# Router logits: four turning banks and a lead of two pairs of tiles

## The diff under test

There are four banks for the turns and four buffers of normalised x in place of two each, and turns and normalisations run two pairs ahead in place of one. The waits for a free bank and a free buffer move with the number of banks; the order of the other work is as before.

```diff
+    BANKS = 4
+    AHEAD = 2
-        xhat = [ph.sb(f"xhat{j}", [P, G, D]) for j in range(2)]
+        xhat = [ph.sb(f"xhat{j}", [P, G, D]) for j in range(BANKS)]
-        turn_ps = [ph.ps() for j in range(2)]
+        turn_ps = [ph.ps() for j in range(BANKS)]
...
                 def turn(g):
                     pe.wait_ge(s["xhat_done"], g + G)
                     ge(pe, s["xhat_second"], g)
-                    ge(pe, s["low"], g - 1)
+                    ge(pe, s["low"], g - BANKS + 1)
...
-                turn(0)
+                for g in range(AHEAD):
+                    turn(g)
                 for g in range(NG):
-                    if g + 1 < NG:
-                        turn(g + 1)
+                    if g + AHEAD < NG:
+                        turn(g + AHEAD)
                     multiply(g)
...
-                    ge(act, s["turned"], g - 1)
+                    ge(act, s["turned"], g - BANKS + 1)
...
+                for g in range(1, AHEAD):
+                    norm_second(g)
                 for g in range(NG):
-                    if g + 1 < NG:
-                        norm_second(g + 1)
+                    if g + AHEAD < NG:
+                        norm_second(g + AHEAD)
                     act.wait_ge(s["turned"], g + 1)
...
                 def norm(g):
-                    ge(dve, s["turned"], g - 1)
+                    ge(dve, s["turned"], g - BANKS + 1)
...
-                norm(0)
+                for g in range(AHEAD):
+                    norm(g)
                 for g in range(NG):
-                    if g + 1 < NG:
-                        norm(g + 1)
+                    if g + AHEAD < NG:
+                        norm(g + AHEAD)
                     low(g)
```

More of the change, by code:

```diff
@@ L2235, in turn @@
                             at = u * KD + k
-                            last = nc.tensor.transpose(turn_ps[g % 2][:, at * P:(at + 1) * P],
-                                                       xhat[g % 2][:, u, k * P:(k + 1) * P], core.ident[:, :])
+                            last = nc.tensor.transpose(turn_ps[g % BANKS][:, at * P:(at + 1) * P],
+                                                       xhat[g % BANKS][:, u, k * P:(k + 1) * P], core.ident[:, :])
                     last.then_inc(s["turned"], 1)
@@ L2265, in norm_second @@
                         act.wait_ge(s["shifted"], 2)
-                    ge(act, s["turned"], g - 1)
-                    nc.scalar.activation(xhat[g % 2][:, 1, :], core.x[:, i, :], ACT.Identity,
+                    ge(act, s["turned"], g - BANKS + 1)
+                    nc.scalar.activation(xhat[g % BANKS][:, 1, :], core.x[:, i, :], ACT.Identity,
                                          bias=shift[:, i:i + 1], scale=core.rstd[:, i:i + 1])\
                         .then_inc(s["xhat_second"], 1)
+                for g in range(1, AHEAD):
+                    norm_second(g)
                 for g in range(NG):
-                    if g + 1 < NG:
-                        norm_second(g + 1)
+                    if g + AHEAD < NG:
+                        norm_second(g + AHEAD)
                     act.wait_ge(s["turned"], g + 1)
-                    nc.scalar.activation(part(g, 0), turned(g % 2), ACT.Copy).then_inc(s["high"], 1)
+                    nc.scalar.activation(part(g, 0), turned(g % BANKS), ACT.Copy).then_inc(s["high"], 1)
             @block.vector
@@ L2278, in norm @@
                 def norm(g):
-                    ge(dve, s["turned"], g - 1)
+                    ge(dve, s["turned"], g - BANKS + 1)
                     for u in range(G if g == 0 else 1):
                         i = g * G + u
-                        nc.vector.tensor_scalar(xhat[g % 2][:, u, :], core.x[:, i, :], core.mean_var[:, i, 0:1],
+                        nc.vector.tensor_scalar(xhat[g % BANKS][:, u, :], core.x[:, i, :], core.mean_var[:, i, 0:1],
                                                 core.rstd[:, i:i + 1], ALU.subtract, ALU.mult)\
@@ L2287, in low @@
                     dve.wait_ge(s["high"], g + 1)
-                    nc.vector.tensor_tensor(part(g, 1), turned(g % 2), part(g, 0), ALU.subtract).then_inc(s["low"], 1)
+                    nc.vector.tensor_tensor(part(g, 1), turned(g % BANKS), part(g, 0), ALU.subtract).then_inc(s["low"], 1)
                 def tiles_of(q):
```

## The program it belongs to

```python
x = x + _layernorm(_L0_attn_ref(_layernorm(x, axis=-1), ...), axis=-1)
x = x + _layernorm(_L0_ffn_ref(_layernorm(x, axis=-1), ...), axis=-1)
...
    xt = x.reshape(-1, H)                       # 4096 rows of 256
    logits = xt @ router_w.T + routing_bias     # 8 experts
    probs = jax.nn.sigmoid(logits)
    topk_p, topk_idx = jax.lax.top_k(probs, TOP_K)
...
    scores = jax.nn.softmax((xf @ gate_w.T).astype(jnp.float32), axis=-1)   # second layer
    top_vals, top_idx = jax.lax.top_k(scores, K)
```

## Baseline

| what | us |
|---|---|
| median of 3 runs (1952.68 to 1955.26) | 1954.78 |
| span of the profiled execution | 1949.9 |
| turns of the first router stage, first and last start | 226.4 and 251.3 |
| turns of the second router stage, first and last start | 1578.9 and 1603.7 |
| VectorE, first and last subtraction of the first stage, start | 228.20 and 252.36 |
| busy over the span: PE, DVE, ACT, POOL | 1639.8, 1433.8, 1093.3, 422.2 |

### One profiled run, no edit

The page is one execution under the profiler, slowest core; times in us unless marked ns, Lnnn a source line. Parts: engine busy times, 40 slices in busy tenths (PEclk is TensorE's granted clock), DMA queues, the critical chain, the costliest instruction groups (busy, mean ns, idle before and its releaser), DMA issues. The chain is left out here.

```text
span 1949.9 us, 42092 instructions
## 1 busy us (share of the span) xinstructions
PE 1639.8 (84%) x15122; PEld 940.4 (48%) x15122; DVE 1433.8 (74%) x2776; ACT 1093.3 (56%) x2216; POOL 422.2 (22%) x545
## 2 busy tenths in 40 slices
PE   3987569989999993767999999999997857999950
PEld 2775459966666661221222222222223646977730
DVE  5776777744444446869999999999982877756657
ACT  1444535533333333524999999999996454544422
POOL 3000236612122222220000000000000125844432
PEclk9999669999999996876999999999998957999975
DMA  6700025521111114431121121121003203444445
GB/s 249 282 1 6 1 90 165 165 68 58 58 61 61 58 39 147 119 93 48 37 63 45 39 63 45 39 62 37 18 18 127 87 1 95 141 130 126 128 135 168
DMA packets 113091, 164.47 MB, mean 84 GB/s; under 512 B 20278, under 2 KB 89788, under 8 KB 110588
## 3 DMA queue, kind: packets, MB, share of 16 engines
q1 hardware_dynamic: 97372, 117.85, 20.2%
q0 software_dynamic: 15520, 43.93, 6.0%
HBM read 89.07 MB, written 72.37 MB: 83 GB/s over the span
## 5 line engine op out<-in xcount | busy, mean ns | idle before, releaser
L1511 DVE TENSOR_REDUCE sa_row_max<-psum 128x1 f32<-128x1024 f32 x512 | 582.4, 1212 | 12.2 <-PE psum L1393 12.1
L1494 ACT ACTIVATE sa_probs<-psum 128x512 f32<-128x512 f32 x1024 | 549.7, 597 | 37.8 <-PE psum L1444 28.4
L1393 PE MATMUL psum<-v_k_max,v_q_stack 48*128 48x512 f16 x1024 | 301.3, 398 | 24.1 <-DVE sa_row_max L1511 16.2
L1424 PE MATMUL psum<-sa_probs,sa_v_now 128*32 128x256 f32 (+1 forms) x3840 | 321.2, 406 | 0.1
L1444 PE MATMUL psum<-v_q_stack,sa_k_main 49*128 49x512 f16 x1024 | 309.6, 384 | 2.3 <-ACT sa_probs L1494 1.4
L1988 PE MATMUL psum<-m0w_all,m0fx_xt_high 128*128 x568 | 193.5, 382 | 0.7 <-DVE m0fx_xt_low L1920 0.7
L1444 PEld LDWEIGHTS psum<-v_q_stack,sa_k_main 49*128 49x128 f16 x1024 | 64.7, 94 | 222.8 <-ACT sa_probs L1494 208.5
L1424 PEld LDWEIGHTS psum<-sa_probs,sa_v_now 128*32 128x32 f32 x3840 | 75.7, 108 | 189.7 <-issue 99.9
L1934 DVE TENSOR_TENSOR m0fx_ht_low<-psum,m0fx_ht_high 128x512 f16<-128x512 f32 x71 | 49.1, 692 | 134.4 <-ACT m0fx_ht_high L1902 134.4
L1317 POOL TENSOR_SCALAR sa_max_half<-sa_o_sb 128x128 f16<-128x128 f32 x32 | 9.2, 288 | 553.3 <-ACT sa_o_sb L1485 553.3
L1896 ACT ACTIVATE m0fx_gate<-psum 128x512 f32<-128x512 f32 x71 | 42.4, 597 | 152.6 <-PE psum L1988 152.6
(11 more groups left out here) (355 smaller groups left out, 3380.5 us busy)
## 6 DMA issues: line engine op xcount, KB each, us to landing
x_rows<-la_blank SPq DMA_DIRECT2D x18, 1032.0 KB, 8.8
v_q_stack<-q_scratch SPq DMA_DIRECT2D x192, 64.0 KB, 2.4
m0s_all<-x_rows SPq DMA_DIRECT2D x71, 129.0 KB, 2.0
m1fx_x_in<-x_rows SPq DMA_DIRECT2D x71, 129.0 KB, 2.2
m0fs_stage<-in_up SPq DMA_DIRECT2D x16, 512.0 KB
m0g_got<-y_rows SPq DMA_DIRECT2D x32, 256.0 KB, 3.9
o_scratch<-sa_o_sb POOLq DMA_DIRECT2D x32, 256.0 KB, 2.5
wo_o_in<-o_scratch SPq DMA_DIRECT2D x32, 256.0 KB, 3.7
```

The costliest lines, as they stand in the source:

```text
L1393: nc.tensor.matmul(mx_ps[m % 2][:, half * 512:(half + 1) * 512], q_stack[h][side:side + ROWS, head, qt * P:(qt + 1) * P], k_max[side:side ...
L1424: last = nc.tensor.matmul(o_ps[32 * g:32 * g + 32, cols], v_now[:, kt, kv, :], probs[(GROUPS * step + g) % 16][:, cols], start=(kt == 0), ...
L1494: nc.scalar.activation(probs[at % 16][:, :], st_ps[bank_of(at)][:, :], ACT.Exp, scale=0.25 / (QK_SCALE * QK_SCALE)).then_inc(s["expd"], 1)
L1511: nc.vector.tensor_reduce(row_max[n % 2][:, at % QT, column:column + 1], mx_ps[m % 2][:, :], AX.X, ALU.max).then_inc(s["maxed"], 1)
```

## Forecast, written ahead of the run

A handshake between engines, not an engine, was taken to bound the two router stages. Per stage, 4 us won less about 0.7 us gives 3.3 us, 6.6 us in all: 1948.2 us, range 1945.0 to 1952.0.

## Timing with the edit

The edit saved 0.59% of the run time.

| | before | changed |
|---|---|---|
| median of 5 runs, us | 1954.78 (1950.82 to 1956.36) | 1942.01 (1939.37 to 1947.02) |
| span of the profiled execution, us | 1949.9 | 1941.8 |
| mean granted TensorE clock over the span | 0.912 | 0.918 |
| first router stage, us | 32.32 | 25.94 |
| second router stage, us | 32.70 | 27.04 |

The changed kernel takes 0.9941 of the time of before, 95% interval 0.9926 to 0.9957, which is 8.4 to 14.5 us less. The two stages together became 65.02 - 52.98 = 12.04 us shorter, so they hold the whole gain. The spans differ by only 8.1 us mainly because this execution reached the first stage 3.19 us later than that of before (228.82 against 225.63), in work that the change doesn't touch.

The account below looks back on a forecast made before the run.

Parts of the forecast that it names:

- a wait between VectorE, ScalarE and TensorE: Router stages' steady stretch: a handshake, not an engine, bounds the loop at 1.74 us a step; four banks and lead two remove it.
- VectorE's own queue: Round steps of the router stages: the slower engine's queue is left, about 5.7 us for four steps, 1.4 us each.
- a turn waiting for a free bank: Router stages: with two banks, the turn of pair g+1 cannot start before the subtraction of pair g-1.
- The steps with round work: Twelve steps of each router stage: about 1.4 us in place of 1.74 us, 4 us won.
- the first steps "win little": First four steps of each router stage: already shorter, so they win little; no size given.
- the 1.36 us of TensorE's queue: Router stages: TensorE's turn plus multiplications back to back, read from 229.39 to 230.75, 1.36 us.
- The deduction of 0.7 us a stage: Each router stage: longer fill and imperfect hand-offs between two nearly balanced engines cost about 0.7 us.
- the 3.3 us forecast: Gain per router stage: 4 us from twelve steps, less about 0.7 us for fill and hand-offs.

## Afterwards

### Why the prediction had the direction and half of the size

The forecast was 1948.2 us, 6.6 us less, with a range of 1945.0 to 1952.0, from the mechanism that a wait between VectorE, ScalarE and TensorE would go and VectorE's own queue would be left. Measured were 1942.01 us, below the range, and 11.5 us less by the ratio of 0.9941.

**The main cause: the lead of two, in TensorE's stream and in the normalisations together.** The two stages hold the gain, 12.04 us by the traces. With the normalisations two pairs ahead but TensorE's turn put back behind the multiplication, 2.15 us of them were left; with the turn in front and the normalisations one pair ahead, 0.60 us. The two parts add up to 2.75 us, so 9.3 us come only when both are there; a rise of the granted clock, which neither part alone brought, is in them. Each part leaves a chain that holds the loop at nearly its old pace. Through TensorE's order it is subtraction, multiplication, turn, copy (2.96 us for two steps). Through VectorE's order it is subtraction, normalisation, turn, copy (2.85 us for two steps), and in a round the index search stands ahead of that normalisation (0.92 us of idle VectorE after each search). For the first chain the trace shows it in the light steps: with only TensorE's order put back, five of them went back to 7.28 us (7.27 before).

**The reason given, a turn waiting for a free bank, was wrong.** The prediction said that with two banks a turn could not start before a subtraction freed its bank. With four banks and the lead of one the kernel kept its time, ratio 1.000 (0.9989 to 1.0011); with three banks and the lead of two the stages were as short as with four. A turn did come after the subtraction two pairs before, but what held it was the multiplication in front of it on TensorE and its own normalisation, which stands behind that subtraction on VectorE; with the bank free it still had to wait for both.

**The steps with round work were sized rightly, in part by luck.** The prediction had 1.4 us in place of 1.74 us on twelve steps, VectorE being the limit, and 4 us a stage. In a round a step measured 1.36 us, VectorE busy in 5.44 of 5.44 us. From the sixth subtraction to the last 3.96 us were won in the first stage and 3.65 us in the second; but these are ten steps and not twelve, and they won up to 0.40 us each in place of 0.34.

**The step that failed: the first steps "win little".** The first five steps of a stage carry no round work, so VectorE needs only 0.97 us for one. The prediction put their gain at next to nothing without a sum; with the 1.36 us of TensorE's queue at the granted clock of 0.50 as floor, their 1.45 us leave little to win. Those five steps fell from 7.27 to 4.86 us in the first stage and from 7.28 to 5.25 in the second, 2.41 and 2.03 us that were not in the sum. TensorE wasn't the floor for two reasons that the traces show: it has two turns made and the third under way when the first subtraction starts (twelve transposes from 229.61 on, the subtraction at 231.39), and its clock rose to 1.00 at 233.2, after which turn and multiplication took 0.88 us.

**The deduction of 0.7 us a stage for the longer fill and for hand-offs was not there.** From the stage's first normalisation to its first subtraction it took 2.57 us before and 2.57 us after; the additional turn falls in large part into a gap of 0.55 us in which TensorE waited anyway. The first five steps and this deduction make 2.4 + 0.7 us in the first stage, and that is the difference between the 3.3 us forecast and the 6.4 us measured.

**The clock: a rise had no term in the forecast, and it brought some.** Raised to 1.00 under the old order, by idle transposes behind each turn, it won 5.33 us in the stages by itself (ratio 0.9968, 0.9956 to 0.9979), because the turn lies in the chain there. In the changed kernel its own share seems small: a round takes 5.44 us at 1.00 and at 0.50. An estimate for the rest, from rows: had the clock stayed at 0.50 in the first stage, three turns of 1.36 us from the third turn's end at 232.2 would put the sixth subtraction at about 237.0 in place of 236.25, some 0.7 us. The two stages, whose clock rose at different times, differ by as much in what they won, 6.38 and 5.66 us. No run held the clock down under the new order, so this share is argued and not shown.

### What to carry to other kernels

Where several engines hand a tile around and none is busy throughout, write down for each engine which instruction stands in front of the one that is late, and close the rings: here a lead paid only when both TensorE's and VectorE's streams had it, and buffers beyond the lead plus one brought nothing. Add up the limits step by step and not as an average over a round, since steps without the extra work have another floor (0.97 us of VectorE's work here, against 1.36 us in a round). A queue length read at a granted clock of 0.50 is not a sure floor: here the clock rose with the change from 0.50 to 1.00, and turn and multiplication fell from 1.36 to 0.88 us.

### What the runs showed of the hardware that was not expected

Additional transposes that nobody reads made the kernel 0.32% faster, since the granted clock went from 0.50 to 1.00. In the changed kernel's first stage the clock rose at 233.2, after TensorE had worked from 229.61 on without a recorded pause; in the kernel before, where the first five steps have a recorded pause of 0.55 us and show 6.61 of 7.27 us busy, it stayed at 0.50 through both stages. Two other rows show TensorE as busy at 0.50, so the busy share of the profile doesn't tell by itself which clock will be granted. In the second stage of the changed kernel TensorE shows 5.42 of 5.44 us busy from 1588.82 to 1594.26 and the clock stays at 0.50. With only TensorE's turn put in front, in the old kernel, it shows no idle time for 8.7 us (8.70 of 8.70 us busy from 231.20 to 239.90) and the clock stays at 0.50 too. Why the clock rose in the changed kernel and not there stays open. In the changed kernel it fell back soon after a pause of 0.85 us, in the first stage (pause up to 246.37, fall at 246.8) and in the second (up to 1588.04, fall at 1588.3); an equal pause up to 240.92 had not lowered it.
